# The units that run ahead of the dense stages: denominator summed on TensorE, cap on POOL, inverse applied a layer later

## The edit

It concerns units 0 to 7, which get a body of their own on each engine (`alone`).

- TensorE adds the third term and the denominator's scans into PSUM (`denominator`), eight more fp32 products of 128x512 a unit; ScalarE reads the sum there. The subtraction of the rounded weight half is now an fp32r product.
- POOL caps the third term's input: it writes `min(side, 30 - u)` into `W_of[l]`, and ScalarE takes the exponential in place. VectorE's product with the side input then needs no cap.
- The Newton step and the final product of a layer (`finish`) stand one layer later in VectorE's program, behind the next layer's third scan.
- `F` and the side input have two buffers; the stores of both results, the load of `x` and the side exponential have new places in ScalarE's order. The loops over these units are unrolled.

```diff
@@ -149,6 +150,8 @@
         W_of = (W, sb("second", SEQ)[:, :])
         RES = work[:, SCAN:part0]
         neg_ident = RES[:, 0:P]
+        side_alone = (K, RES[:, SEQ:2 * SEQ])
+        F_alone = (F, RES[:, 2 * SEQ:3 * SEQ])
         Z0, Z1, SQ, RS, OV, R, SG, XL0, XL1, RL0, RL1 = (work[:, part0 + i * HALF:part0 + (i + 1) * HALF] for i in range(11))
         more = sb("more", 4 * HALF)
         RL2, RL3, RS1, SQ1 = (more[:, i * HALF:(i + 1) * HALF] for i in range(4))
...
@@ -378,29 +382,20 @@
                     tile(g, last)
             close(eng.value_load(cuts[0:1, EXPERTS - 1:EXPERTS], min_val=1, max_val=ROUTED_TILES - 2) + 1)
 
-        def with_halves(eng, unit, fill, tail, alone):
-
-
-            with eng.Fori(0, UNITS_PER_HALF - 1) as v:
-                for par in range(2):
-                    unit(2 * v + par, par, lambda i: alone(2 * v + par, i), True, True, False)
-            last = ALONE - 1
-            unit(last - 1, 0, lambda i: alone(last - 1, i), True, True, False)
-
-            def last_alone(i):
-                fill(-1, STEPS - FILLS_PER_UNIT + i, first=False, prev=False, next_=True)
-                alone(last, i)
-
-            unit(last, 1, last_alone, True, True, False)
+        def with_halves(eng, alone, unit, fill, tail):
+
+            for u in range(ALONE - 1):
+                alone(u, lambda i: None)
+            alone(ALONE - 1, lambda i: fill(-1, STEPS - FILLS_PER_UNIT + i, first=False, prev=False, next_=True))
             for q in range(UNITS_PER_HALF):
                 u = ALONE + q
                 unit(u, q % 2, lambda i: fill(0, q * FILLS_PER_UNIT + i, first=True, prev=False, next_=True),
-                     False, prompt(u), u > ALONE)
+                     prompt(u), u > ALONE)
             for h in range(1, HALVES - 2):
                 for q in range(UNITS_PER_HALF):
                     u = h * UNITS_PER_HALF + ALONE + q
                     unit(u, q % 2, lambda i: fill(h, q * FILLS_PER_UNIT + i, first=False, prev=True, next_=True),
-                         False, prompt(u), not prompt(u - 1))
+                         prompt(u), not prompt(u - 1))
             for h in range(HALVES - 2, HALVES):
                 for i in range(STEPS):
                     fill(h, i, first=False, prev=True, next_=h < HALVES - 1)
...
@@ -527,19 +522,16 @@
                 sp.wait_ge(s["split_pe"], u * 4 + (m + 1))
                 sp.dma_start(raw_w[m], shared_w[ds((u * 4 + m) * P, P), :]).then_inc(raw_sem[m], 16)
 
-            def alone(u, i):
-
-                if isinstance(u, int) and u == 2 * UNITS_PER_HALF - 2 and i == 0:
+            def alone(u, fill):
+
+                if u == ALONE - 2:
                     for k, step in first_half[:AHEAD]:
                         load_piece(0, k, step)
-                if isinstance(u, int) and u == 2 * UNITS_PER_HALF - 1:
-                    return
-                if i == 4:
-                    load_raw(u + 1, 0)
-                    load_raw(u + 1, 1)
-                if i == 7:
-                    load_raw(u + 1, 2)
-                    load_raw(u + 1, 3)
+                for i in range(FILLS_PER_UNIT):
+                    fill(i)
+                if u < ALONE - 1:
+                    for m in range(4):
+                        load_raw(u + 1, m)
 
             sp.wait_ge(s["prep"], 1)
             sp.dma_start(K, side_t[0:P, :]).then_inc(s["k_in"], 16)
...
@@ -643,10 +635,20 @@
                 pool.wait_ge(s["nb"], n + 1)
                 pool.dma_start(W_of[l], G, accum_op=ALU.add).then_inc(s["num_added"], 16)
 
-            clip(0, 0)
-            with pool.Fori(0, ALONE // 2) as v:
-                clip(2 * v + 1, 1)
-                clip(2 * v + 2, 0)
+            def clip_alone(u, l):
+
+                pool.wait_ge(s["k_in"], (u + 1) * 16)
+                pool.wait_ge(s["gated_out" if l == 0 else "ratio_out"], u * 16 + 1)
+                apart(pool)
+                pool.tensor_scalar(W_of[l], side_alone[u % 2], side_cap[:, u + l * BLOCKS:u + l * BLOCKS + 1], None, ALU.min)\
+                    .then_inc(s["wc"], 1)
+
+            clip(0, side_of[0])
+            pool.wait_ge(s["prep"], PREP + 8)
+            for u in range(ALONE):
+                clip_alone(u, 0)
+                clip_alone(u, 1)
+                clip(u + 1, side_alone[(u + 1) % 2])
             for u in range(ALONE, BLOCKS):
                 h, q = (u - ALONE) // UNITS_PER_HALF, u % UNITS_PER_HALF
                 if q == 1:
...
@@ -732,12 +734,20 @@
                 sc.wait_ge(s["gated"], u + 1)
                 sc.dma_start(side_of[par], side_t[ds(u % BLOCKS * P, P), :]).then_inc(s["k_in"], 16)
 
+            def store_gated(u):
+                sc.wait_ge(s["gated"], u + 2)
+                sc.dma_start(gated_dram[u * P:(u + 1) * P, :], W_of[0]).then_inc(s["gated_out"], 16)
+
+            def store_ratio(u):
+                sc.wait_ge(s["ratio"], u + 2)
+                sc.dma_start(ratio_dram[u * P:(u + 1) * P, :], W_of[1]).then_inc(s["ratio_out"], 16)
+
             def load_x(u, par):
 
                 sc.wait_ge(s["wv_done"], 2 * u)
                 sc.dma_start(x_of[par], x_t[ds(u % BLOCKS * P, P), :]).then_inc(s["x_in"], 16)
 
-            def unit(u, par, fill, summed_by_pe, prompt, pending):
+            def unit(u, par, fill, prompt, pending):
 
                 fill(0)
 
...
@@ -757,15 +767,6 @@
                     sc.wait_ge(s["gated_out" if l == 0 else "ratio_out"], u * 16 + 1)
                     apart(sc)
                     sc.activation(W_of[l], side_of[par], ACT.Exp, bias=uu[:, ds(u + l * BLOCKS, 1)]).then_inc(s["euk"], 1)
-
-                def store_gated():
-                    sc.wait_ge(s["gated"], u + 2)
-                    sc.dma_start(gated_dram[ds(u * P, P), :], W_of[0]).then_inc(s["gated_out"], 16)
-                    load_side(u + 1, 1 - par)
-
-                def store_ratio(u):
-                    sc.wait_ge(s["ratio"], u + 2)
-                    sc.dma_start(ratio_dram[ds(u * P, P), :], W_of[1]).then_inc(s["ratio_out"], 16)
 
                 def inverse(l):
                     at = ds(u + l * BLOCKS, 1)
...
@@ -830,13 +833,79 @@
                 sc.dma_start(split_dram[ds((u * 4 + m) * (2 * P), 2 * P), :].rearrange("(j p) c -> p j c", p=P),
                              split_w[m].bitcast(i32).rearrange("p (j c) -> p j c", j=2)).then_inc(split_sem[m], 16)
 
-            def alone(u, i):
-                for m in range(4):
-                    if i == 3 * (m // 2):
-                        split_raw_hi(u, m)
-                for m in range(4):
-                    if i == 4 * (m // 2) + 2:
-                        split_raw_lo(u, m)
+            def alone(u, fill):
+
+                side = side_alone[u % 2]
+
+                def h_edge(l):
+                    sc.wait_ge(s["h_fwd"], u * 2 + l + 1)
+                    apart(sc)
+                    sc.activation(edge_in[:, 0:1], F_alone[l][:, SEQ - 1:SEQ], ACT.Copy, scale=edge[:, u + l * BLOCKS:u + l * BLOCKS + 1])\
+                        .then_inc(s["h_edge"], 1)
+
+                def n_edge(l):
+                    sc.wait_ge(s["nf"], u * 2 + l + 1)
+                    apart(sc)
+                    sc.activation(edge_in[:, 1:2], G[:, SEQ - 1:SEQ], ACT.Copy, scale=edge[:, u + l * BLOCKS:u + l * BLOCKS + 1])\
+                        .then_inc(s["n_edge"], 1)
+
+                def euk(l):
+                    sc.wait_ge(s["wc"], u * 2 + l + 1)
+                    apart(sc)
+                    sc.activation(W_of[l], W_of[l], ACT.Exp, bias=uu[:, u + l * BLOCKS:u + l * BLOCKS + 1]).then_inc(s["euk"], 1)
+
+                def inverse(l):
+                    n, at = u * 2 + l, slice(u + l * BLOCKS, u + l * BLOCKS + 1)
+                    sc.wait_ge(s["h_all"], n + 1)
+                    apart(sc)
+                    sc.activation(F_alone[l], DEN, ACT.Relu, bias=neg_low[:, at]).then_inc(s["den"], 1)
+                    sc.wait_ge(s["den"], n + 1)
+                    wait(sc, "newton2", n)
+                    apart(sc)
+                    sc.activation(N, F_alone[l], ACT.Ln, bias=low[:, at]).then_inc(s["g_ln"], 1)
+                    sc.wait_ge(s["g_ln"], n + 1)
+                    sc.activation(N, N, ACT.Exp, scale=-1.0).then_inc(s["g_inv"], 1)
+
+                split_raw_hi(u, 0)
+                split_raw_hi(u, 1)
+                fill(0)
+                if u < ALONE - 1:
+                    wait(sc, "wv_done", 2 * u)
+                    sc.dma_start(side_alone[(u + 1) % 2], side_t[(u + 1) * P:(u + 2) * P, :]).then_inc(s["k_in"], 16)
+                h_edge(0)
+                n_edge(0)
+                euk(0)
+                sc.wait_ge(s["x_in"], (u + 1) * 16)
+                sigmoid(X, X, "sig_steps", u, "sig_x")
+                fill(1)
+                split_raw_lo(u, 0)
+                split_raw_lo(u, 1)
+                inverse(0)
+                if u:
+                    store_ratio(u - 1)
+                split_raw_hi(u, 2)
```

(170 more changed lines are left out.)

## What the kernel has to compute

```python
# side = k = v, [4, 1024 steps, 1024 channels]; two such layers (L0, L1), each with its own w, u
ek = exp(minimum(k, 30)); ekv = ek * v
nf, df = forward scans of ekv and ek:  a = a * decay + ekv
nb, db = backward scans of ekv and ek
euk = exp(minimum(u + k, 30))                 # the third term
num = nf + nb - ekv + euk * v
den = df + db - ek + euk
base = sigmoid(r) * (num / maximum(den, 1e-8))
x = x + linear(cond_L0(x, side));  x = x + moe(cond_L1(x, side))   # moe: shared ffn and 32 experts
```

## Baseline

| | before |
|---|---|
| median of 3 runs | 4634.94 us (4631.78 to 4636.45) |
| profiled execution | 4634.28 us, span 4632.6 us |
| PE busy | 4437.5 us, 96% |
| DVE busy | 2545.4 us, 55% |
| ACT busy | 1797.6 us, 39% |
| POOL busy | 832.2 us, 18% |
| 200 to 300 us: PE, DVE, ACT, POOL busy | 73.66, 94.10, 63.74, 8.99 us |
| 200 to 300 us: granted clock, DMA share | 0.86, 0.73 |

### Its profile

How to read it: one execution, slowest core, us unless ns; L and a number is a source line. 1 busy time by engine, 2 the same in 40 slices (tenths; PEclk the granted TensorE clock), 3 DMA queues, 4 the chain that set the end, 5 groups by cost and what they waited for, 6 DMA issues and landing times.

```text
span 4632.6 us, 60811 instructions
## 1 busy us (share of the span) xinstructions
PE 4437.5 (96%) x19790; PEld 3531.5 (76%) x19793; DVE 2545.4 (55%) x2723; ACT 1797.6 (39%) x2596; POOL 832.2 (18%) x1011
## 2 busy tenths in 40 slices
PE   6786999999999999999999999999999999999999
PEld 2244877778787787788888888888888888888887
DVE  8998999999999643333323434445341243333432
ACT  5665555655555323222322323334231242222331
POOL 1011101011110026111111112111111121111111
PEclk8887999999999999999999999999999999999999
DMA  6676878878888676644444545555552264444543
GB/s 227 249 268 204 288 267 281 283 253 297 275 287 270 240 256 204 229 153 113 117 113 110 171 110 166 168 168 169 165 168 59 61 194 139 113 113 114 164 112 63
DMA packets 253974, 857.06 MB, mean 185 GB/s; under 512 B 28832, under 2 KB 61728, under 8 KB 229024
## 3 DMA queue, kind: packets, MB, share of 16 engines
q1 hardware_dynamic: 172944, 572.77, 35.0%
q0 software_dynamic: 53776, 182.09, 18.3%
q10 hardware_dynamic: 27136, 100.67, 5.7%
HBM read 652.40 MB, written 181.01 MB: 180 GB/s over the span
## 4 chain that ended last, share of the span: by engine, by line
PE 55%; DMA 1%; issue 1%; DVE 1%; ACT 0%; POOL 0%; POOLq 0%; DVEq 0%; ACTq 0%
PE ps L1716 34%; PE ps L1730 16%; PE ps L1649 3%; PE ps L1705 1%; DMA work<-rows_dram,row_idx 1%; PE ps L1573 1%; DVE halves L1467 0%; ACT halves L948 0%; DMA out<-work,add_idx 0%; DVE work L1494 0%; PE ps L1616 0%; POOL acc L595 0%; POOL out L610 0%; POOLq L594 0%; DVE halves L1472 0%
## 5 line engine op out<-in xcount | busy, mean ns | idle before, releaser
L1716 PE MATMUL ps<-halves 128*128 128x512 f32 x7152 | 1699.2, 393 | 3.5 <-DVE halves L1472 2.8
L1716 PEld LDWEIGHTS ps<-halves 128*128 128x128 f32 x7152 | 1338.1, 189 | 280.3 <-DVE halves L1472 3.1
L1573 PE MATMUL ps<-halves 128*128 128x512 f32 x6144 | 1437.6, 394 | 7.6 <-DVE work L1340 2.6
L1573 PEld LDWEIGHTS ps<-halves 128*128 128x128 f32 x6144 | 1155.7, 189 | 268.7 <-issue 24.4
L1730 PE MATMUL ps<-halves 128*128 128x512 f32 x3576 | 834.9, 389 | 1.3 <-DVE halves L1488 1.3
L1730 PEld LDWEIGHTS ps<-halves 128*128 128x128 f32 x3576 | 671.2, 188 | 140.8 <-DVE halves L1488 1.6
L1472 DVE TENSOR_TENSOR halves<-ps,halves 128x1024 fp32r<-128x1024 f32 x150 | 183.7, 1225 | 913.2 <-ACT halves L948 913.2
L610 POOL DMA_INDIRECT out<-work,add_idx x149 | 249.8, 1676 | 1417.8 <-DVE work L1494 1217.7
L948 ACT ACTIVATE halves<-ps 128x1024 fp32r<-128x1024 f32 x150 | 154.1, 1027 | 872.6 <-PE ps L1716 872.6
L1467 DVE TENSOR_TENSOR halves<-work,halves 128x1024 fp32r<-128x1024 f32 (+1 forms) x320 | 440.2, 1435 | 87.0 <-ACT halves L952 87.0
L952 ACT ACTIVATE halves<-work 128x1024 fp32r<-128x1024 f32 (+1 forms) x320 | 369.1, 1228 | 71.8 <-PE ps L1730 56.5
(11 more groups left out here) (205 smaller groups left out, 3681.4 us busy)
## 6 DMA issues: line engine op xcount, KB each, us to landing
halves<-split_dram SPq DMA_DIRECT2D x512, 512.0 KB, 5.8
work<-expert_w SPq DMA_DIRECT2D x192, 1024.0 KB, 5.9
split_dram<-halves ACTq DMA_DIRECT2D x32, 1024.0 KB, 4.9
plain<-shared_w SPq DMA_DIRECT2D x32, 512.0 KB, 3.3
gated_dram<-work ACTq DMA_DIRECT2D x32, 512.0 KB, 4.3
work<-side_t ACTq DMA_DIRECT2D x32, 512.0 KB, 5.9
work<-x_t ACTq DMA_DIRECT2D x32, 512.0 KB, 4.1
ratio_dram<-second ACTq DMA_DIRECT2D x32, 512.0 KB, 5.4
```

The source lines that it names most:

```text
L1573: last = pe.matmul(bank(k % 4), w, op[:, part], start=(c == 0 and w is w_hi and op is hi), stop=(c == CB - 1 and w is w_lo))
L1716: last = pe.matmul(ps_h[:, a * 512:a * 512 + 512], xp[:, xk * P:(xk + 1) * P], wp[:, rhs], start=(xk == 0 and xp is xhi and wp is whi[q]), ...
```

## A guess before measuring

A new circle through POOL's caps and ScalarE's stores was to set the pace instead of VectorE: six turns +10 us, first unit about 4 shorter, end some 6 later, sum +10 to +12, giving 4645 us, range 4612 to 4656.

## Measured

The kernel needs nearly the same time, 0.31% more.

The changed kernel takes 4648.99 us, the median of 10 runs (4645.81 to 4656.82), against 4636.19 us for the kernel before in the same series: a ratio of 1.0031, 95% interval 1.0021 to 1.004. That is 12.8 us slower by the medians. (The ratios here are taken over all runs of a series, so they differ a little from the quotient of two medians.) It lies in the predicted range and 4 us above the predicted time.

What follows compares the result with a forecast made beforehand.

Steps and rivals of the forecast that it cites:

- circle: First eight units: POOL's caps wait for result stores that ScalarE issues behind its inverses; about 37.5 us a turn against 35.8.
- The size of a turn: From one unit's first third-term exponential to the next's: 36.7 us summed, about 37.5 us with handovers.
- The ratio store: One term of the turn between third-term exponentials, booked with 5.4 us.
- POOL's two third-term caps: Terms of the turn: 3.3 and 3.4 us for two POOL caps in a row, 3.4 for the next cap.
- tenth or two for each handover: Allowance for handovers in the turn, raising its sum from 36.7 to about 37.5 us.
- Six turns cost 10 us: First eight units: six turns at about 37.5 us against 35.8 cost some 10 us.
- The first unit: First unit of the changed stretch: without the ratio store, about 4 us shorter.
- The end of the stretch: Late last gated store, then side load, cap and exponential: the next unit starts some 6 us later against its predecessor.
- TensorE has room for its new sums: First eight units: TensorE, at about 73% share, has room for eight more fp32 matmuls a unit.
- The strongest way to the other side: Early stores or unseen slack open the circle: seven units at 31.5 us, 4605 us; faster by over 0.2% given 0.18.

## Looking back

### Why the prediction was right, and where its sum was not

The prediction's claim was that the change takes work off VectorE, the busiest engine there, and gives nothing, because POOL's new cap writes into the tile from which the last unit's result is stored, so that a circle through two stores, two inverses and three caps sets the pace instead; with a late start of the ninth unit the kernel would take 4645 us. It took 4648.99 us against 4636.19 before, 12.8 us slower. The main cause is that circle. With the caps written to tiles of their own, so that the wait for the store falls on the exponential behind them and nothing else changes, the kernel took 4622.09 us, 27 us less, and a unit in the middle 32.0 us, where it had been 35.4 with the change and 35.6 before it.

Point by point:

- *The size of a turn.* It was estimated at 37.5 us and measured 36.1 on average. Two errors nearly cancelled. The ratio store was booked with the page's median of 5.4 us and took 3.6 from its issue to the start of the cap; POOL's two third-term caps were booked with 3.3 to 3.4 us and took up to 4.6, beside VectorE's operations, against 2.8 where VectorE stood idle. The rest is mostly the "tenth or two for each handover", 0.8 us in sum: the spans booked already held them.
- *Six turns cost 10 us.* This term was mis-sized. Units 2 to 6 together took 177.2 us against 177.9 (the first two 35.0 and 33.2, the next three 36.3 to 36.4): the circle was about as long as VectorE's old round, so it ate the saving of some 18 us there (five times 35.6 less 32.0, the pace with the circle open) and lost nothing beyond it. The first unit won 6.0 us where 4 were said, and not only for want of the ratio store: VectorE also has 3.8 us less to do in it, the second layer's Newton step and final product, which moved into the next unit.
- *What was not seen at all.* At unit 7 the first weight pieces for the dense half, six loads of 512 KB, are issued together 8 us ahead of the gated store. The cap behind the store started 12.5 us after its issue instead of 4.1, and the unit took 44.7 us against 35.3. With the loads spread over three earlier units, unit 7 took 37.3 us and the kernel 4642.84 us. The kernel before issues the same six loads at 220.85 us and takes 35.3 us for its unit 7. There the next store of a result goes out at 230.67, and what waits for that store, an exponential, starts only at 254.09, 23 us later, so a delay of 8 us would not show. That this slack is the reason was read from the trace and not tested.
- *The end of the stretch.* Booked with 6 us, it cost 15.1. Of these, 3.8 are no wait at all: VectorE does the last layer's Newton step and final product there, which the shift by one layer has left over. The larger part is a wait. ScalarE issues the side load of the ninth unit behind the last gated store and then stands still in its program for 7.2 us, until POOL has capped it; the rounding of the last result pieces, which VectorE and TensorE's dense products need, stands behind that in ScalarE's order. These rows of the changed kernel's timeline show both waits, and behind them the work left over:

```profile
309.25 0.34 ACTq L739 DMA_DIRECT2D gated_dram<-work  x1
309.63 1.90 ACTq L735 DMA_DIRECT2D work<-side_t  x1
...
317.52 1.06 ACT L730 ACTIVATE work<-work 128x1024 f32<-128x1024 f32 x1 [7.22 <-POOL work L621]
...
318.48 1.13 ACT L986 ACTIVATE halves<-more 128x512 fp32r<-128x512 f32 x2
319.13 0.69 DVE L1477 TENSOR_TENSOR halves<-more,halves 128x512 fp32r<-128x512 f32 x1 [10.13 <-ACT halves L986]
319.74 1.28 DVE L1139 SCALAR_TENSOR_TENSOR work<-work,low 128x1024 f32<-128x1024 f32 x1
321.05 1.22 DVE L1141 SCALAR_TENSOR_TENSOR work<-work 128x1024 f32<-128x1024 f32 x1
322.31 1.28 DVE L1126 SCALAR_TENSOR_TENSOR second<-ps,neg_gain,work 128x1024 f32<-128x1024 f32 x1
```

  With that load and exponential moved early, unit 8 fell from 55.5 to 49.1 us, and the stretch from the last gated store to the ninth unit's start from 14.9 to 8.4 us: this order is 6.4 of the 15.1 us. What is left beside it and the 3.8, some 5 us, was not separated. The kernel took 4644.69 us, a timed difference of 4 us that is within the noise of the two series.
- *TensorE has room for its new sums.* Right. With eight more fp32 products a unit it was busy 77% of the time between 87 and 187 us, against 75% before, at a granted clock of 0.91 against 0.85. With the circle open it did the same work in units of 32 us at 80% busy.
- *The strongest way to the other side*, an open circle at 31.5 us a unit and 4605 us: with the caps in their own tiles, the weight loads spread and the side load early, all at once, the kernel took 4609.95 us, and units 2 to 7 took 31.9 us each. So the price of the alternative was right, and circle, burst and end together account for the loss: the work that the change adds costs little of its own.

The mechanism was thus right, but that the total came out within 4 us is luck: 10 us of loss were put into the middle, where none arose. The burst, which the prediction left out, brought 9.4 us, and the end 9.1 us more than was booked for it; of these the first unit gave back 2.0 us and the dense halves 2.6.

### What to carry to other kernels

When a step is taken off the busiest engine and given to one that must wait for a buffer, follow the new wait once round through the program order of every engine that it crosses and compare the turn with the busiest engine's own round. Here two caps of 3 to 4.6 us on an engine that was 35% busy stood in a ring of 36 us, and giving them tiles of their own was worth 27 us. A ring with no slack also passes on whole a delay that the order before had room for: look for bursts of loads ahead of the stores that it waits for, and for a wait at the end of the stretch that blocks unrelated work behind it.

### What the runs showed of the hardware

POOL's cap of a 128x1024 fp32 tile took 2.8 us where VectorE stood idle and mostly 4.0 to 4.6 us beside VectorE, 6.5 and 6.7 us in two cases; an operation of VectorE with two inputs from SBUF took 2.07 us beside a cap and 1.26 us without. The two rows below, of the changed kernel, are such a pair:

```profile
194.54 4.45 POOL L643 TENSOR_SCALAR work<-work,side_cap 128x1024 f32<-128x1024 f32 x1 [10.52 <-issue]
...
196.27 2.07 DVE L1139 SCALAR_TENSOR_TENSOR work<-work,low 128x1024 f32<-128x1024 f32 x1
```

The Trainium skill, page "SBUF — State Buffer", section "SBUF: two separate sides", says that VectorE and GpSimd take turns at a port pair which one instruction holds for its whole length, also for a VectorE operation with two inputs from SBUF against a GpSimd operation that reads SBUF. The trace agrees in that both were held up, by 0.8 us and 1.6 us; which of the two held the port when, the rows don't show. With the cap in its own tile these delays went on (2.07 us again) and the units still took 32.0 us, so the contention was not what held the units at 36 us, beyond what it added to the ring.

A store of 512 KB released its waiter 3.2 to 4.3 us after its issue in units 2 to 6. Behind a burst of six loads of the same size, issued by another engine 8 us ahead, it took 12.5 us, and with the burst 10.8 us ahead 8.8 us; in both cases the waiter started about 20 us after the burst's first issue.
